# The first stage's x tiles loaded from ScalarE's queue, the adjacency strips from the sync engine's

## The diff under test

The loads of x leave the sync engine's program. ScalarE issues the first four x tiles before its first relu, and x tile t + 4 directly after the relu of step t. The sync engine issues nothing but the two small weights and the 32 strips.

```diff
         @block.sync
         def _(sp):
             sp.dma_start(acol[:, :], a_col).then_inc(wa_in, 16)
             sp.dma_start(wct[:, :], wc_t).then_inc(wa_in, 16)
-            for kind, t in order:
-                if kind == "a":
-                    sp.dma_start(up[:, cut(t)], up_d[:, cut(t)]).then_inc(a_in[t], 16)
-                    sp.dma_start(lo[:, cut(t)], lo_d[:, cut(t)]).then_inc(a_in[t], 16)
-                    continue
-                if t >= XR:
-                    sp.wait_ge(stats_own, t - XR + 1)
-                sp.dma_start(xt[:, t % XR], x_tiles[t]).then_inc(x_in[t % XR], 16)
+            for t in range(T):
+                sp.dma_start(up[:, cut(t)], up_d[:, cut(t)]).then_inc(a_in[t], 16)
+                sp.dma_start(lo[:, cut(t)], lo_d[:, cut(t)]).then_inc(a_in[t], 16)
...
         @block.scalar
         def _(act):
+            def load(t):
+                if t >= XR:
+                    act.wait_ge(stats_own, t - XR + 1)
+                act.dma_start(xt[:, t % XR], x_tiles[t]).then_inc(x_in[t % XR], 16)
+
+            for t in range(XR // 2):
+                load(t)
             for t in range(T):
                 act.wait_ge(added, t + 1)
                 act.activation(lo[:, cut(t)], up[:, cut(t)], ACT.Relu,
                                accum_out=sym[:, t:t + 1]).then_inc(relued, 1)
+                if t + XR // 2 < T:
+                    load(t + XR // 2)
```

## The program it belongs to

```python
# x: (8, 2048, 128), adj: (2048, 2048)
h = jnp.maximum(_layernorm(x, axis=-1), 0.0)      # mean and variance over the last axis
# first layer, A = adj
A_norm = jax.nn.relu((A + A.T) * 0.5)
D = jnp.sum(A_norm, axis=1)
d_inv_sqrt = jnp.where(D > 0, D_safe ** (-0.5), 0.0)
...
x = x + _L0_gnn_ref(h, L0_gnn_W, adj)             # then L1, L2, L3 in the same way
```

## The kernel as it stood

| | |
|---|---|
| time, median of 3 runs | 2828.88 us (2822.18 to 2831.4) |
| the profiled execution: its own time | 2830.62 us |
| the profiled execution: span of the trace | 2828.8 us |
| granted TensorE clock, mean | 0.977 |
| PE, DVE, ACT, POOL busy in the span | 93%, 73%, 54%, 16% |
| first stage, to its last VectorE instruction | 81.2 us of the span |

### Profiler output for the unedited kernel

How to read it: one execution, slowest core, us unless ns; L and a number is a source line. 1 busy time by engine, 2 the same in 40 slices (tenths; PEclk the granted TensorE clock), 3 DMA queues, 4 the chain that set the end, 5 groups by cost and what they waited for, 6 DMA issues and landing times. The chain is left out here.

```text
span 2828.8 us, 38942 instructions
## 1 busy us (share of the span) xinstructions
PE 2623.1 (93%) x13989; PEld 2215.9 (78%) x13989; DVE 2073.5 (73%) x3540; ACT 1531.2 (54%) x2473; POOL 447.1 (16%) x261
## 2 busy tenths in 40 slices
PE   7689999799999998999999998898889898999978
PEld 7578887799999997888887876777778687878734
DVE  8767666567777766776756866878787877888866
ACT  2674554646665555343434344767677675343356
POOL 2101011100011003132301321001011002314410
PEclk9999999699999999999999999999999999999999
DMA  9545544412222327876677774111111227887578
GB/s 372 166 147 185 170 153 143 159 46 75 75 79 87 90 76 260 312 271 233 223 268 262 259 258 153 45 45 31 60 49 41 75 60 233 290 280 241 177 256 340
DMA packets 312733, 476.96 MB, mean 169 GB/s; under 512 B 19137, under 2 KB 144097, under 8 KB 308321
## 3 DMA queue, kind: packets, MB, share of 16 engines
q1 hardware_dynamic: 309088, 462.01, 48.6%
q10 hardware_dynamic: 3456, 12.58, 1.1%
HBM read 377.90 MB, written 96.62 MB: 168 GB/s over the span
## 5 line engine op out<-in xcount | busy, mean ns | idle before, releaser
L1195 PE MATMUL l_acc<-l_a_hi,l_g_hi 128*128 128x512 f32 x1344 | 526.5, 392 | 15.1 <-DVE l_g_lo L1110 15.1
L1195 PE MATMUL l_acc<-l_a_lo,l_g_hi 128*128 128x512 f32 x1344 | 524.0, 390 | 0.0
L1195 PE MATMUL l_acc<-l_a_hi,l_g_lo 128*128 128x512 f32 x1344 | 523.9, 390 | 0.0
L1636 PE MATMUL n_acc<-n_hb,n_p 128*128 128x129 f32 x4096 | 473.9, 276 | 25.0 <-DVE n_p L1562 19.8
L1636 PEld LDWEIGHTS n_acc<-n_hb,n_p 128*128 128x128 f32 x4096 | 465.9, 193 | 29.1 <-issue 15.5
L1035 ACT ACTIVATE l_a_hi<-ring_a 128x1024 fp32r<-128x1024 f32 x168 | 177.8, 1058 | 469.2 <-PE l_acc L1195 445.9
L1562 DVE SCALAR_TENSOR_TENSOR n_p<-ring_a,n_cols,c_mT 128x2048 f32<-128x2048 f32 x128 | 296.9, 2346 | 93.5 <-ACT ring_a L1525 73.5
L1107 DVE TENSOR_TENSOR l_a_lo<-ring_a,l_a_hi 128x1024 fp32r<-128x1024 f32 x168 | 233.5, 1390 | 154.7 <-ACT l_a_hi L1035 154.4
L998 POOL TENSOR_TENSOR ring_h<-ring_h 128x512 f32<-128x512 f32 x120 | 217.7, 1819 | 781.8 <-DMA ring_h<-h 354.3
L2265 ACT ACTIVATE r_gate<-r_ps,r_bias 128x512 f32<-128x512 f32 (+2 forms) x504 | 295.6, 639 | 82.5 <-PE r_ps L2437 59.4
L1195 PEld LDWEIGHTS l_acc<-l_a_hi,l_g_hi 128*128 128x128 f32 x1344 | 253.1, 188 | 69.2 <-issue 11.8
(11 more groups left out here) (252 smaller groups left out, 4340.7 us busy)
## 6 DMA issues: line engine op xcount, KB each, us to landing
ring_a<-in_adjT_dram SPq DMA_DIRECT2D x288, 512.0 KB, 4.6
ring_h<-h SPq DMA_DIRECT2D x192, 256.0 KB, 5.1
ring_h<-h2b SPq DMA_DIRECT2D x96, 256.0 KB, 4.8
l_raw<-in_rows_dram SPq DMA_DIRECT2D x64, 256.0 KB, 3.1
l_raw<-in_adjT_dram SPq DMA_DIRECT2D x64, 256.0 KB, 3.7
x_ends<-x SPq DMA_DIRECT2D x16, 1024.0 KB, 8.9
x<-x_ends SPq DMA_DIRECT2D x16, 1024.0 KB, 7.8
z<-l_res SPq DMA_DIRECT2D x64, 256.0 KB, 3.7
```

The lines of the kernel that those rows point to most:

```text
L1195: last = pe.matmul(acc[:, i], lhs[:, g % RING, b * D:(b + 1) * D], rhs[:, g % RING, cc * CW:(cc + 1) * CW], start=(j == 0 and lhs is g_hi ...
L1636: last = pe.matmul(acc[:, k, o:o + D + 1], pr[:, j % DEPTH, t * P:(t + 1) * P], hb[:, b.par, j], start=(j == 0 and o == 0), stop=(j == T - 1),
```

## Timing with the edit

Change in run time: +0.46%.

The changed kernel took 2844.38 us in the median (2838.47 to 2848.17, 7 runs), the kernel before 2833.54 us (2822.18 to 2834.12, 7 runs): 1.0046 times as long, 95% interval 1.0031 to 1.0061 (worked out over all runs; the quotient of the two medians is 1.0038). The median is 10.8 us longer. That difference is known to some 4 us only: the first 3 of these 7 runs of the kernel before have a median of 2828.88 us, and 25 later ones of 2829.88 us. In the traces the next stage issues its first transfer at 92.98 us instead of 81.48 us, 11.5 us later; the first line is of the kernel before, the second of the kernel after.

The account below looks back on a forecast made before the run. The prediction took the first stage as bound by transfers early and by VectorE late. Losses of 0 to 5 us early and 4 to 9 us late, about 10 us in all, gave 2839 us, range 2829 to 2850.

Parts of the forecast that it names:

- The strips come earlier and stop being the limit.: First stage: with all strips queued at once on the sync engine's queue, VectorE is no longer held by them; no size.
- That closes a loop over two steps: First stage: x tile t+4, issued after relu t, is wanted after addition t+1; early 10.1 us expected, late 6.5 to 8.2.
- Six early steps lose 0 to 5 us: Early first stage, transfer-bound: some 6 us a step against a queue full of strips, instead of 5.34; loss 0 to 5 us.
- six late steps lose 4 to 9 us: Late first stage, VectorE-paced: 3.3 to 4.1 us a step instead of 2.6; loss 4 to 9 us.
- Nothing later overlaps this stage, so the loss reaches the end.: After the first stage: its whole loss, about 10 us, shows in the kernel's time.
- The other side: First stage: x tiles land in 3 us, VectorE keeps its pace, early strips remove its waits; about 2824 us.

## Afterwards

### Why the prediction was right

- **The main cause.** The forecast was some 10 us more, 2839 us. Each x tile is issued after one addition and wanted directly after the next one, and it takes about 7 us to land while the strips are moving. VectorE therefore waits 16.6 us for x tiles, against none before, and saves only 6.4 us of waits for strips; the first stage ends 11.5 us later and the kernel takes 10.8 us longer in the median (2844.4 against 2833.5 us), 1.0046 times over all runs (1.0031 to 1.0061). With one tile more of lead and nothing else changed, the waits for x were 1.2 us and the kernel took 2833.1 us, 1.0007 times the kernel before (0.9993 to 1.0021). With one tile less they were 60.6 us and it took 2882.2 us. The time came out 5.4 us above the forecast one; 4.7 us of this are the median of the kernel before, which was 2828.9 us when the forecast was made.

- **"The strips come earlier and stop being the limit."** Right: VectorE's waits for strips fell from 7.7 to 1.3 us.

- **"That closes a loop over two steps", made of relu, transfer, statistics and addition.** The loop was right in kind, but the relu's 1.70 us was not in it. The load stands behind the relu in ScalarE's program, but the trace has the relu starting at 28.55 us and the load being issued at 28.56: it went out when the relu began, not when it ended. (With half of the strips' bytes left out, a load issued at 36.43 us had packets under way between 37.4 and 37.6 us, while the relu beside it ran until 37.90.) What stood against this is a longer landing than the 6.5 us that was forecast beside the strips from 4.9 and 3.2 us, which were stores of a quieter stage: the x loads issued from 20 to 60 us took 7.0 us in the median. These two errors cancel in part, and that is luck: the forecast had some 6 us a step early, the two steps from addition 2 to addition 4 took 5.6 us each, against 5.2 before (25.79 to 36.20 us in the trace). The loop of the forecast also left out the aggregation of statistics after every fourth tile, 2.2 us of VectorE. The two steps from addition 3 to addition 5, which hold one, took 14.3 us against 11.2 before. Of the stage's 11.5 us, 5.6 fell on the two single steps with an aggregation between additions 4 and 9: there VectorE had waited for no strip before, so the early strips saved nothing, and the loss did not fall evenly as the sum had it.

- **"Six early steps lose 0 to 5 us", "six late steps lose 4 to 9 us".** Addition 0 begins 0.35 us earlier than before, addition 6 begins 4.06 us later (49.76 against 45.70), addition 12 begins 10.46 us later (77.90 against 67.44). Both terms lie in their bounds: 4.4 us in the six steps up to addition 6, and 6.4 us in the six from there to addition 12. The last 1.0 us is the wait for the last tile, 0.97 us. The late loop was forecast at 3.3 to 4.1 us a step; the two steps from addition 10 to addition 12 took 3.5 us each, again without the relu and with a landing of 4.1 us.

- **"Nothing later overlaps this stage, so the loss reaches the end."** Right: 11.5 us at the stage's end, 10.8 us in the medians.

- **The other side: tiles that land in 3 us even beside the strips.** They took 7.0 us there. Where half of the strips' bytes were left out, tiles issued after the strips had been moved took 3.6 us and the waits for x fell to 7.6 us, so the landing time was the right condition to name. But 7.6 us of waits were left: the loop did not stay under VectorE's own pace even then. The kernel took 2830.4 us, with half of the strips' bytes gone; that tiles landing in 3 us beside all strips would have given the 2824 us named for this case is not shown.

- **Rivals.** That ScalarE's queue or its issues are slow as such is refuted: with a lead of five the tiles took 7.2 us to land, no less than with four, and the time came back. A lead is worth something only up to a point: with eight tiles ahead no wait for x was left, but the strips were waited for 10.4 us, the next stage began 2.6 us later than with five (85.19 against 82.62 us), and the kernel took 2834.0 us, 1.0012 times the kernel before (0.9999 to 1.0025); the times of the two are not told apart. None of the three leads that were tried (3, 5 and 8) was faster than the kernel before; with transfers at 411 to 414 GB/s in the middle of the stage, loading x from a second queue added no bytes a second. The Trainium skill says the same under "DMA: Bandwidth & Descriptors", "Issuing engines are not separate DMA queues": transfers issued by different engines run on the same 16 DMA engines and interleave. This case's traces agree, with the two rates just given.

### What to carry to other kernels

When a load moves behind an instruction of a compute engine, count the time from that instruction to the one that needs the data, and hold it against the landing time measured beside the traffic that will then be running, not against that of a quiet stretch (7.0 against 3.6 us here). A load in the queue's own order can take long to land without harm (15.5 us in the median for x before the change, without one wait for x), since it was issued that much earlier than needed. A second queue moves the order of the bytes, not their rate: raise the lead until the wait is gone. Beyond that, what comes earlier pushes something else back (10.4 us of waits for strips with eight tiles ahead, though the kernel's time did not show it clear of noise).

### What the runs showed of the hardware that had not been expected

**Two queues share the engines packet for packet.** This is the DMA view of the changed kernel from 38 to 39.8 us: packets, MB, and share of the 16 engines, for the sync engine's queue (q1) and ScalarE's (q10).

```profile
q1 hardware_dynamic: 88, 0.37, 51.4%
q10 hardware_dynamic: 88, 0.36, 50.0%
```

A single tile in ScalarE's queue gets half of the engines against a queue full of strips. The Trainium skill states this under "DMA: Bandwidth & Descriptors", "Queues, rings and completion order": each DMA engine goes round between the queues that have work, a packet at a time. The trace agrees as far as counts go, with 88 packets to 88; the order of the packets was not looked at.

Half of the rate does not explain 7 us, though. Tile 6 was issued at 28.56 us, and these are the two queues in the same view from 30.5 to 31.5 us, and then from 31.5 to 32.5 us:

```profile
q1 hardware_dynamic: 70, 0.42, 101.1%
```

```profile
q1 hardware_dynamic: 64, 0.31, 75.3%
q10 hardware_dynamic: 25, 0.10, 25.1%
```

Of ScalarE's queue nothing moved from 30.5 to 31.5 us; a view of 30 to 32 us has none of its packets either, one of 32.0 to 32.1 us has the first 3, 3.5 us after the issue. The tile before it had been taken up at 30.20 us, so it did not stand in the way any more. A tile issued at 71.93 us, beside nothing else, had moved 0.21 MB between 73 and 74 us. So the longer landing has two parts, a later begin and half of the rate.

The later begin goes with the strips as well. In the run with half of the strips' bytes, a tile was issued at 36.43 us, after the strips had been moved. Nothing was moved up to 37.4 us, and this is the DMA view from 37.4 to 38.4 us:

```profile
q10 hardware_dynamic: 73, 0.30, 98.0%
```

That is 1.0 us after the issue instead of 3.5: some 2.5 of the 3.4 us by which a landing beside the strips is longer (7.0 against 3.6 us). What in the sync engine's full queue holds the other queue's begin back stays open.
